# Mixtures of experts: all experts on all tokens, against rows sent to two experts each

## The edit

The order of work is turned: level 0 up to its mixture for all four groups, then the mixture for all 4,096 tokens, and so on for the others. The router of each group picks two experts per token and computes, by matmuls with triangular and all-one matrices, the token's place in each expert's list. GpSimd scatters each token's row (512 bytes, 128 rows to a call) to its two places in a DRAM buffer. When all groups are routed, VectorE lists the blocks: at most 23 of 512 rows, each of one expert. For every block the sync engine reads the expert's and the row's offset from that list and loads the weights and the rows; the rows are transposed, taken through both layers, and stored as rows. GpSimd gathers each token's two result rows, VectorE weighs and adds them, and TensorE transposes the sum back. The routing of a group goes step by step beside the next group's attention. The shared expert runs for all groups ahead of the blocks of the first mixture. The row buffer is zeroed once at the start, and one set of activations is kept in DRAM over the last mixture. The core of the diff:

```diff
+TOKENS = BATCH * P
+BLOCKS = 2 * TOKENS // TOK + EXPERTS - 1
+ROWS = EXPERTS * TOKENS + TOKENS
...
+    def blocks_of(name, glu):
+        width = columns(expert_entries(glu))[1]
+        for b in range(BLOCKS):
+            out.append(dict(name=f"{name}_b{b}", group=None, entries=[], column=0, width=width, block=(name, b),
+                            freed=[("rows", (name, b))]))
...
+    for part in range(len(MIXTURES) + 1):
+        for g in range(GROUPS):
+            out += sequence(part, g)
+        if part < len(MIXTURES):
+            out.append(MIXTURES[part])
...
+                def routing(st):
+                    n = st["name"]
+                    for c in C:
+                        b = bank(("row_raw", n, c), ("row", (n, c)), "head")
+                        for s in S:
+                            ins = nc.tensor.transpose(cols(b, s), cols(B[st["src"]][c], s), ident[:])
+                        ins.then_inc(*made("row_raw", (n, c)))
+                        yield
+                        yield
+                        b = bank(("rank_raw", n, c), ("rank", (n, c)), "head")
+                        pe.wait_ge(*have("picked", (n, c)))
+                        for s in S:
+                            out = b[:, s * EXPERTS:(s + 1) * EXPERTS]
+                            for i in range(s + 1):
+                                nc.tensor.matmul(out, (onesb if i < s else before)[:], picked[c][:, i, :],
+                                                 start=(i == 0), stop=(i == s))
+                        for s in S:
+                            ins = nc.tensor.matmul(b[:, PER * EXPERTS:(PER + 1) * EXPERTS], onesb[:], picked[c][:, s, :],
+                                                   start=(s == 0), stop=(s == PER - 1))
+                        ins.then_inc(*made("rank_raw", (n, c)))
+                        yield
+                        yield
+                def route(st, second, then):
+                    drain(second)
+                    late[0] = routing(st)
+                    step(then)
+                    step(then)
...
+                    def turn(k):
+                        b = bank(("xturn_raw", n, k), ("xturn", (n, k)))
+                        pe.wait_ge(*have(f"block_loaded{k % 2}", (n, k)))
                         for s in S:
-                            ins = nc.tensor.transpose(b[0:3 * EXPERTS, s * P:(s + 1) * P],
-                                                      gsplit[c][:, s].rearrange("p i e -> p (i e)"), identb[:])
-                        ins.then_inc(*made("gate_rows", (n, c)))
-                    def down(e, c):
-                        last = (e, c) == work_items[-1]
-                        if not (st["shared"] and e == 0):
-                            b = bank(("gate_wide", n, e, c), ("gate_copy", (n, e, c)))
-                            if e == st["shared"]:
-                                pe.wait_ge(*have("gateT", (n, c)))
-                            nc.tensor.matmul(b[:, 0:TOK], gpick[:, e - st["shared"]], gateT[c][:], start=True,
-                                             stop=True).then_inc(*made("gate_wide", (n, e, c)))
+                            ins = nc.tensor.transpose(cols(b, s), xblock[k % 2][:, s, :], ident[:])
+                        ins.then_inc(*made("xturn_raw", (n, k)))
+                    def up(k):
+                        arrived(f"{n}_b{k}")
+                        pe.wait_ge(*have("xturn", (n, k)))
+                        src = xturn[k % 2]
+                        for m in range(2 if st["glu"] else 4):
+                            for w, label, by in ((("w1", "gate_raw", "silu"), ("w0", "hid_raw", "gated")) if st["glu"] else
+                                                 (("W1", "hid_raw", "hid"),)):
+                                b = bank((label, n, k, m), (by, (n, k, m)))
+                                nc.tensor.matmul(b[:, 0:TOK], E(st, k, w)[:, m * P:(m + 1) * P], src,
+                                                 start=True, stop=True).then_inc(*made(label, (n, k, m)))
+                    def down(k):
                         M = 2 if st["glu"] else 4
-                        b = bank(("expert", n, e, c), ("expert_taken", (n, e, c)))
-                        w = W(f"{base}_w2_{e}" if st["glu"] else f"{base}_W2_{e}")
+                        w = E(st, k, "w2" if st["glu"] else "W2")
+                        b = bank(("expert", n, k), ("rows", (n, k)))
                         for m in range(M):
-                            pe.wait_ge(*have("gated" if st["glu"] else "hid", (n, e, c, m)))
-                            ins = nc.tensor.matmul(b[:, 0:TOK], w[:, m * P:(m + 1) * P], hid[c][:, m, :],
-                                                   start=(m == 0), stop=(m == M - 1))
-                            if m == M - 1:
-                                ins.then_inc(*made("expert", (n, e, c)))
-                            if last and m in (M // 2 - 1, M - 1):
-                                step(then)
-                    for i in range(len(work_items) + 1):
-                        if i < len(work_items):
-                            up(*work_items[i])
-                        if i == 0:
-                            warm(7 if st["on"] == "probs" else 4)
-                            drain(second)
-                        if i == 1:
-                            warm(6 if st["on"] == "probs" else 3)
-                            for c in C:
-                                gate_rows(c)
-                            if st["glu"]:
-                                warm(29)
-                        if i:
-                            down(*work_items[i - 1])
+                            pe.wait_ge(*have("gated" if st["glu"] else "hid", (n, k, m)))
+                        for s in S:
+                            for m in range(M):
+                                ins = nc.tensor.matmul(cols(b, s), cols(hid[k % 2][:, m, :], s), w[:, m * P:(m + 1) * P],
+                                                       start=(m == 0), stop=(m == M - 1))
+                        ins.then_inc(*made("expert", (n, k)))
+                    if st["shared"]:
+                        for i in range(ALL + 1):
+                            if i < ALL:
+                                shared_up(i)
+                            step(late[0])
+                            step(late[0])
+                            if i:
+                                shared_down(i - 1)
+                    drain(late[0])
+                    turn(0)
+                    for k in range(BLOCKS + 1):
+                        if k + 1 < BLOCKS:
+                            turn(k + 1)
+                        if k < BLOCKS:
+                            up(k)
+                        if k:
+                            down(k - 1)
...
+                def combine(st, second, then):
+                    n = st["name"]
+                    drain(second)
+                    for c in C:
+                        b = bank(("proj", n, c), ("residual", (n, c)))
+                        pe.wait_ge(*have("mixed", (n, c)))
+                        for s in S:
+                            ins = nc.tensor.transpose(cols(b, s), back[c][:, 0, s, :], ident[:])
+                        ins.then_inc(*made("proj", (n, c)))
...
+                    def rows(k):
+                        dve.wait_ge(*have("expert", (n, k)))
+                        if k >= 2:
+                            dve.wait_ge(*have(f"block_stored{k % 2}", (n, k - 2)))
+                        V.tensor_tensor(yrow[k % 2], banks.where(("expert", n, k))[:, 0:TOK].rearrange("p (s d) -> p s d", s=PER),
+                                        E(st, k, "b2").unsqueeze(1).to_broadcast([P, PER, P]), ALU.add
+                                        ).then_inc(*made("rows", (n, k)))
...
+                def combine(st, second, then):
+                    n, g = st["name"], st["group"]
+                    drain(second)
+                    for c in C:
+                        q = g * CHAINS + c
+                        dve.wait_ge(*have(f"gathered{c}", (n, c, 1, PER - 1)))
+                        for s in S:
+                            ins = V.tensor_scalar(back[c][:, 0, s, :], back[c][:, 0, s, :], share[:, q, 0, s:s + 1], None, ALU.mult)
+                        link(ins)
+                        for s in S:
+                            ins = V.scalar_tensor_tensor(back[c][:, 0, s, :], back[c][:, 1, s, :], share[:, q, 1, s:s + 1],
+                                                         back[c][:, 0, s, :], ALU.mult, ALU.add)
+                        ins.then_inc(*made("mixed", (n, c)))
+                    for c in C:
+                        dve.wait_ge(*have("proj", (n, c)))
+                        V.tensor_tensor(B["u"][c][:], banks.where(("proj", n, c))[:, 0:TOK], B[st["src"]][c][:], ALU.add
+                                        ).then_inc(*made("residual", (n, c)))
...
+                def scatter(st):
```

(157 more changed lines are left out.)

706 lines of the change are left out of this document (432 added, 274 removed).

## The program it belongs to

```python
shared = new_gelu(xf @ Wfc_s + bfc_s) @ Wproj_s + bproj_s
logits = xf @ Wr
...
topk_p, topk_i = jax.lax.top_k(probs, TOP_K)
topk_p = topk_p / jnp.sum(topk_p, axis=-1, keepdims=True)
...
for e in range(N_EXPERTS):
    h = new_gelu(xf @ Wfc[e] + bfc[e]) @ Wproj[e] + bproj[e]
    routed = routed + h * gate[:, e:e + 1]
```

## Where the time went without the edit

| what | value |
|---|---|
| time, median of 3 | 5580.98 us (5578.56 to 5584.9) |
| the profiled execution | 5597.74 us, span 5596.0 us |
| TensorE matmul busy | 5139.7 us, 92% |
| VectorE busy | 2828.0 us, 51% |
| ScalarE busy | 2960.4 us, 53% |
| GpSimd busy | 410.2 us, 7% |
| DMA | 85.85 MB, mean 15 GB/s |
| mean granted TensorE clock | 0.983 |

### Its profile

One profiled execution on the slowest core, in us unless ns is written; L12 is line 12 of the kernel. 1 busy time (PEld: TensorE's weight loads), 2 busy tenths in 40 slices (PEclk: granted clock), 3 DMA queues, 4 the chain that ended last, 5 costly groups with the idle time before them and its releaser, 6 DMA issues.

```text
span 5596.0 us, 82497 instructions
## 1 busy us (share of the span) xinstructions
PE 5139.7 (92%) x28904; PEld 2649.0 (47%) x28904; DVE 2828.0 (51%) x6586; ACT 2960.4 (53%) x10225; POOL 410.2 (7%) x930
## 2 busy tenths in 40 slices
PE   7999999989899999898989999999898999989989
PEld 4444445544444444454444444445444444445543
DVE  4255555563525555556352555555625255555562
ACT  4444565564644446556464444655645445465564
POOL 0000101110000010111000001011100000102110
PEclk9999999999999999999999999999999999999999
DMA  1100000000010000000001000000010100000000
GB/s 38 42 4 7 15 23 9 9 1 29 11 42 6 7 18 18 8 9 1 28 12 42 7 6 18 18 10 8 1 33 10 39 7 7 23 16 9 5 1 19
DMA packets 22501, 85.85 MB, mean 15 GB/s; under 512 B 2512, under 2 KB 3024, under 8 KB 21968
## 3 DMA queue, kind: packets, MB, share of 16 engines
q1 hardware_dynamic: 22096, 80.58, 4.5%
HBM read 78.47 MB, written 2.10 MB: 14 GB/s over the span
## 4 chain that ended last, share of the span: by engine, by line
PE 73%; DVE 18%; ACT 5%; issue 3%; DVEq 0%
PE bank L996 10%; PE bank L969 8%; PE bank L604 7%; PE bank L756 6%; PE bank L773 6%; DVE rowmax L1461 5%; PE bank L962 4%; PE bank L636 3%; PE bank L930 3%; PE bank L680 2%; PE bank L913 2%; PE bank L624 2%; PE bank L742 2%; DVE probsT L1522 2%; PE bank L812 2%
## 5 line engine op out<-in xcount | busy, mean ns | idle before, releaser
L1146 ACT ACTIVATE work<-bank,rowmax 128x128 f32<-128x128 f32 (+1 forms) x3072 | 1061.2, 398 | 191.4 <-DVE rowmax L1461 191.4
L1461 DVE TENSOR_REDUCE rowmax<-bank 128x4 f32<-128x512 f32 (+2 forms) x1152 | 608.9, 578 | 430.9 <-PE bank L756 314.0
L604 PE MATMUL bank<-mask_causal,identb 128*128 128x512 bf16 x2820 | 789.3, 389 | 15.0 <-DVE qd L1400 8.7
L773 PE MATMUL bank<-ident,work 128*128 128x128 f32 (+1 forms) x4096 | 632.6, 281 | 149.0 <-DVE probsT L1522 114.9
L1146 ACT ACTIVATION_READ_ACCUMULATOR work<-bank,rowmax 128x1 f32 x3072 | 752.7, 245 | 0.0
L773 PEld LDWEIGHTS bank<-ident,work 128*128 128x128 f32 (+1 forms) x4096 | 477.5, 144 | 366.3 <-DVE probsT L1522 188.9
L1257 ACT ACTIVATE work<-bank,small 128x512 f32<-128x512 f32 x544 | 371.2, 688 | 480.9 <-PE bank L969 480.4
L996 PE MATMUL bank<-work,slot 128*128 128x512 f32 x1344 | 611.8, 593 | 0.0
L1718 DVE SCALAR_TENSOR_TENSOR part<-bank,small,sq 128x512 f32<-128x512 f32 x192 | 144.1, 751 | 794.9 <-PE bank L996 785.0
L1522 DVE COPY probsT<-bank 128x512 f32<-128x512 f32 (+2 forms) x832 | 475.9, 600 | 55.2 <-PE bank L773 50.1
L1795 POOL TENSOR_TENSOR ptmp<-work 128x512 f32<-128x512 f32 (+1 forms) x128 | 127.5, 996 | 4946.4 <-ACT work L1144 4882.2
(11 more groups left out here) (292 smaller groups left out, 6966.4 us busy)
## 6 DMA issues: line engine op xcount, KB each, us to landing
slot<-in_w_stream SPq DMA_DIRECT2D x68, 512.0 KB, 3.3
slot<-in_w_stream SPq DMA_DIRECT2D x32, 768.0 KB, 3.9
slot<-in_w_stream SPq DMA_DIRECT2D x32, 384.0 KB, 3.1
small<-in_w_small SPq DMA_DIRECT2D x1, 2288.0 KB, 8.2
xin<-in_x SPq DMA_DIRECT2D x8, 256.0 KB, 4.0
out<-x SPq DMA_DIRECT2D x8, 256.0 KB, 2.0
ctx<-in_ctx SPq DMA_DIRECT2D x8, 77.0 KB, 3.5
```

The costliest lines, as they stand in the source:

```text
L604: nc.tensor.matmul(b[:], identb[:], mask["causal"][:].unsqueeze(1).to_broadcast([P, 4, P]), start=True, stop=True)
L773: ins = nc.tensor.transpose(b[0:nk, j * P:(j + 1) * P], probs[t % 2][:, r, j, 0:nk], ident[:])
L1146: ins = nc.scalar.activation(out, raw, ACT.Exp, bias=top, accum_out=expsum[t % 2][:, 4 * r + j:4 * r + j + 1])
L1461: V.tensor_reduce(m[:, 4 * r:4 * r + J], banks.where(("scores", n, c, s, r))[:, 0:J * nk] .rearrange("p (j k) -> p j k", j=J), AX_X, ALU.m ...
```

## Expected

TensorE was taken to bound the kernel where the change acts: 870 us gained less 426 given back (205 calls, 75 around mixtures, 96 mixing, 50 routing) saves 444. Predicted 5,140 us, 8 in 10 between 4,940 and 5,310.

## Measured

New time over old: 0.917, so faster.

The changed kernel takes 5119.09 us (median of 4, 5100.97 to 5124.5), the kernel before 5579.77 us in the same comparison (median of 4, 5571.51 to 5584.9). The ratio is 0.917, with a 95% interval of 0.9144 to 0.9195. Faster was forecast, at 5,140 us.

A forecast was written before the change was run, and what follows sets the result against it.

The forecast's parts named there:

- The gross gain: In the three mixtures: old items removed less blocks and shared expert added, 812 us, with filler and gaps 870 us.
- 1,345 of old items: Matmul time removed from the old mixtures: 527 us in the first, 364 in the second, 454 in the third.
- some 60 of filler and gaps: At the old mixture entries: filler matmuls and gaps that vanish, some 60 us saved.
- 533 of blocks and the shared expert: Work added in the mixtures: 23 blocks each at 7.4, 7.4 and 6.0 us, 478; shared expert 55.
- The indirect calls: Row transfers in series on GpSimd: pitch bounded by 0.8 to 3.3 us, taken as 1.6; exposed ones cost 205 us.
- 128 of them exposed: Calls not beside attention: 32 before the second and third mixture, 48 first gathers after each, 48 in the last mixture.
- 75 us of routing, listing and landing: Around each mixture: routing, listing the blocks and landing of rows give back 75 us.
- the notion that GpSimd alone sets the length of the kernel's end: After the last mixture: the other three groups' gathers, 48 calls in series on GpSimd at 1.6 us, counted as exposed.
- Mixing and routing: Mixing two rows on VectorE with transposes back costs 96 us at entries; routing steps inside attention cost 50.
- about 8 us at each of 12 entries: At 12 entries: mixing two rows on VectorE, with transposes back, costs about 8 us each, 96 in all.
- The way in which it could have been slower: Indirect calls of 5 us or more: 128 exposed take 640 us, some 5,650 us total; slower by over 0.2% given 0.08.

## Looking back

### Why the prediction came out right

**The main cause.** Within an old mixture TensorE ran the items (one expert on 512 tokens) end to end, 7.09 us each in the first and third mixture and 5.37 in the second, so the time went with their number. Cutting 64 items per mixture to 23 blocks is what made the kernel faster: in the old kernel with only three of the eight routed experts computed, thus about as many items (80) as the change has blocks and shared items (77) and no row sent anywhere, the time fell from 5581 to 4804.7 us. The changed kernel, at 5119.1, pays 314 us of that back, net, for routing the tokens, sending the rows and mixing the results.

**The gross gain** was forecast as 870 us: 1,345 of old items and some 60 of filler and gaps, less 533 of blocks and the shared expert. By the two timelines the old mixtures lasted 1459.3 us; shared expert and blocks now take 560.2 from first matmul to last (59.8, 174.1, 147.2 and 179.2), which is 899. The block was priced at 7.4 us and takes 7.44. The second mixture's block was priced at 6.0 and comes every 6.4, because its rows do not always arrive in time. The 60 us for filler and gaps had no row behind them, and they were too few: the second and third old mixtures lasted 428.1 and 504.5 us where items of 364 and 454 were counted, 115 us more.

**The indirect calls** (GpSimd sends or fetches 128 rows with each) were forecast at 1.6 us each with 128 of them exposed, and 75 us of routing, listing and landing around the mixtures: 280 us. The timeline of GpSimd at the entry of the second mixture shows their pitch (busy us, then the idle time before each):

```profile
2271.28 0.98 POOL L2081 DMA_INDIRECT expert_rows<-back,to_row  x1 [22.40 <-ACT back L1378]
2272.57 0.96 POOL L2081 DMA_INDIRECT expert_rows<-back,to_row  x1 [0.30 <-issue]
...
2290.41 0.96 POOL L2081 DMA_INDIRECT expert_rows<-back,to_row  x1 [0.31 <-issue]
```

They come every 1.26 us, and the stops are where they were forecast. TensorE's timeline there and at the exit (L1031 is the router, L1054 the last matmul that works out the tokens' places, L1092 the first block's transposes, L1145 those of the mixed rows):

```profile
2264.10 1.88 PE L1031 MATMUL bank<-small,x 128*128 128x8 f32 x8 [2.16 <-DVE x L1485]
...
2273.58 0.25 PE L1054 MATMUL bank<-picked,onesb 128*128 128x8 bf16 x4
2296.52 1.08 PE L1092 MATMUL bank<-ident,qd 128*128 128x128 f32 x4 [22.69 <-DMA qd<-expert_rows]
...
2461.26 1.09 PE L1145 MATMUL bank<-ident,back 128*128 128x128 f32 x4 [17.57 <-DVE back L1989]
2471.26 1.08 PE L1145 MATMUL bank<-ident,back 128*128 128x128 f32 x4 [8.91 <-DVE back L1989]
```

From the last router matmul to the first block pass 30.5 and 30.9 us before the second and third mixture, and none before the first, where the shared expert fills the time. Behind each mixture 17.5 us pass until the first chain's rows are there, and 9 more until the second's. Together 114 us within the mixtures and about 18 in the parts behind the first two. The end of the kernel, where four groups are only gathered, mixed and normed, grew from 17.6 to 93.9 us. That is about 208 us of the 280, counted by place: it holds the mixing, transposes and norms of the kernel's end too. Two steps were mis-sized: the pitch, 1.26 us for 1.6, and the notion that GpSimd alone sets the length of the kernel's end. With half of all calls left out the kernel took 5073.1 us, 46 less, where leaving out half of the 128 exposed calls at 1.26 us would be 81; the last rounds of the end, one per group, still came 20 us apart, because mixing, transposes and two norms follow each other there with nothing beside them.

**Mixing and routing** were forecast at 96 and 50 us, 146 in all. The three parts ahead of the mixtures grew by 19.9, 76.3 and 136.1 us, 232 together; without the waits for the second chain's rows, about 214. So the sum was too small by 68, and its shares were the wrong way round. With mixing left out, and the transposes back kept, the kernel took 5093.3 us, 26 less: the step "about 8 us at each of 12 entries" failed, for about 2 are mixing, and the transposes are busy for about 2 more (25.6 us over all 12). Routing inside attention cost more than its operations: letting ScalarE copy the turned rows ahead of its exponentials instead of behind them, the same work, brought 53 us (5066.0). The routing borrows a PSUM bank (a buffer of matmul results) from attention, and the copy that frees it stood behind 16 exponentials, so that TensorE waited for the bank twice in each of nine attentions, up to 4.8 us. What is left of the 214 us, some 135, was not isolated. The traces show two things that lie in it.

The first is the groups' entries into the parts behind the first and second mixture: from a group's first router matmul to the next group's first norm pass 11 to 14 us, six times and 78 us in all, in which no attention and no expert runs. In the old kernel the first expert matmul followed the first router matmul within about 1 us.

The second is TensorE's clock, for which the forecast had no term. In the three parts TensorE's matmuls are busy for 3830.7 us where they were for 3707.6, 123 more. Only about 40 of these are the matmuls of routing and the transposes of mixed rows; the other 80 or so are matmuls that the old kernel has too, and they last longer. Ahead of the first mixture the granted clock was 0.95 to 0.96 in the old kernel and is 0.93 in the changed one; ahead of the third it was 0.97 to 0.99 and is 0.95. With ScalarE's copy ahead of the exponentials, as many matmul records were busy 42 us shorter in the profiled execution, so the 80 and the 53 overlap. How the entries and the clock share the rest is not shown.

**Why it came out right as a whole**: 899 - 208 - 214 = 477 us, as the two profiled spans differ (the medians differ by 461); the forecast had 870 - 280 - 146 = 444. Calls too dear by 72, work on the engines too cheap by 68: that the two nearly cancelled was luck. The gross gain carried the forecast, since its items and blocks were read from rows.

**The way in which it could have been slower**, calls of 5 us or more, did not come about: the pitch was 1.26 us for sending and 1.25 for fetching, and the calls of a group were over well within the next group's attention (16 calls, 20 us).

### What to carry to other kernels

When a dense stage runs end to end on one engine, price leaving out work by that engine's pitch in the timeline, and check it with the old kernel doing less, before anything is moved: that separates the gain from its price. Then look for the price outside the stage: what new steps borrow in the loops they are woven into (a bank, a place in an engine's queue), and where the last group's transfers have nothing to run beside them. A small step laid into another loop should hand its buffer back ahead of the loop's long operations, not behind them. And compare the busy time of the same matmuls before and after: they can last longer too, here by some 80 us.

### What the runs showed of the hardware

An indirect DMA of 128 rows of 512 bytes keeps GpSimd busy for 0.94 to 0.98 us in 363 of 384 cases (1.47 at most), and in a series the next follows 0.30 us later. The medians, 0.96 us for scatter and 0.94 for gather, are the same beside attention on the other engines as alone; the longest calls stand beside attention. It lands 2.2 us (scatter) and 2.5 us (gather) after its issue, by the medians. The Trainium skill, page "DMA: Bandwidth & Descriptors", section "Anatomy of one DMA — SWDGE (gpsimd) path", gives a fixed part of about 2.0 us and bytes over 436e3 per transfer; an estimate from it for 64 KB is 2.15 us, with which the trace agrees for the scatter's landing; the gather's is 0.35 us longer. The same section of the Trainium skill calls the making of descriptors small and variable; the trace has 0.95 us of GpSimd for 128 rows, and with the 0.30 us between calls that is the pitch of calls in series.

Stretches at a lower clock stand behind stops of TensorE. One follows a wait of 4.37 us, from 163.8 us on, for the routing's copy inside attention. The changed kernel's stretches there (stretch and its length; busy time of TensorE's matmuls, its weight loads, VectorE, ScalarE and GpSimd, with instructions; then granted clock, DMA share, GB/s):

```profile
160.00:164.00 4.00, 3.84 (x19) 1.57 (x18) 2.44 (x4) 2.69 (x17) 0.00 (x0) 1.00 0.00 0
164.00:168.00 4.00, 0.00 (x0) 0.00 (x0) 2.42 (x11) 4.00 (x23) 0.00 (x0) 1.00 0.00 0
168.00:172.00 4.00, 3.80 (x17) 2.83 (x17) 1.38 (x2) 0.90 (x3) 0.00 (x0) 0.57 0.02 4
172.00:176.00 4.00, 4.00 (x46) 1.86 (x46) 2.58 (x5) 2.11 (x14) 0.00 (x0) 1.00 0.00 0
```

The granted clock is 1.00 (2.4 GHz) before the stop and through it, and 0.57 just after, near the lower level of 1.2 GHz. Behind the stop of 22.7 us ahead of the second mixture the eight matmul records of the first block's first layer took longer too:

```profile
2300.53 5.80 PE L1103 MATMUL bank<-qd,slot 128*128 128x512 f32 x8
2306.16 0.60 PE L1092 MATMUL bank<-ident,qd 128*128 128x128 f32 x4
2306.60 3.60 PE L1103 MATMUL bank<-qd,slot 128*128 128x512 f32 x8
```

They took 5.80 us against 3.60 in the next block, with a granted clock of 0.59 from 2300 to 2306 us and 1.00 from 2306 to 2310. Over the whole kernel the mean granted clock fell from 0.983 to 0.948. That the added stops brought it down is argued from such places and was not tested by itself.
